# Rows normalised by VectorE directly behind their moments, in a fused attention and feed-forward kernel

**Trace summary.** One profiled execution on the slowest core, in us unless ns is written; L12 is line 12 of the kernel. 1 busy time (PEld: TensorE's weight loads), 2 busy tenths in 40 slices (PEclk: granted clock), 3 DMA queues, 4 the chain that ended last, 5 costly groups with the idle time before them and its releaser, 6 DMA issues.

```text
span 4385.7 us, 59116 instructions
## 1 busy us (share of the span) xinstructions
PE 3312.0 (76%) x21180; PEld 1748.2 (40%) x21180; DVE 2759.3 (63%) x6518; ACT 1540.9 (35%) x3108; POOL 1747.1 (40%) x2542
## 2 busy tenths in 40 slices
PE   5558876788768877688776887678886788778876
PEld 3323443343434444344343443344343443434324
DVE  6844584856749566584656747486583856749437
ACT  2214333333324433233333333333333333324342
POOL 2621262633526244261533515354261633526216
PEclk8779898899979998799888999889997898979887
DMA  2022101121020210202102111112101121020210
GB/s 61 1 60 65 37 4 37 34 65 37 3 64 7 65 37 3 70 1 65 37 3 71 39 39 28 37 34 65 37 3 37 34 65 37 3 70 1 71 24 10
DMA packets 96908, 160.62 MB, mean 37 GB/s; under 512 B 13904, under 2 KB 33232, under 8 KB 95568
## 3 DMA queue, kind: packets, MB, share of 16 engines
q1 hardware_dynamic: 94704, 155.76, 14.1%
q10 hardware_dynamic: 1888, 0.84, 0.1%
HBM read 81.05 MB, written 58.72 MB: 32 GB/s over the span
## 4 chain that ended last, share of the span: by engine, by line
PE 33%; DVE 27%; POOL 15%; issue 11%; ACT 7%; DMA 5%; SPq 1%; POOLq 0%; ACTq 0%; DVEq 0%; another core or an unknown queue 0%
DVE NM L1474 8%; POOL HQ L756 4%; PE PS L1003 3%; PE PS L814 3%; DMA BIG<-content_parts_d 3%; PE PS L1076 3%; PE PS L1138 3%; PE PS L849 3%; PE PS L944 2%; PE PS L850 2%; POOL SC L750 2%; ACT XN L1226 2%; DVE ST L1380 2%; PE PS L1135 2%; PE PS L832 2%
## 5 line engine op out<-in xcount | busy, mean ns | idle before, releaser
L1214 ACT ACTIVATE BIG<-PS 128x512 f32<-128x512 f32 (+3 forms) x1536 | 701.7, 489 | 1006.6 <-PE PS L850 1002.5
L1474 DVE TENSOR_REDUCE NM<-PS 128x1 f32<-128x512 f32 (+3 forms) x1536 | 798.8, 546 | 126.4 <-PE PS L835 93.2
L832 PE MATMUL PS<-BIG 128*128 128x512 f16 (+3 forms) x1536 | 486.2, 351 | 314.6 <-DVE NM L1474 226.8
L849 PE MATMUL PS<-BIG 128*128 128x512 f16 (+3 forms) x1536 | 519.6, 346 | 121.6 <-ACT BIG L1214 51.3
L680 POOL TENSOR_SCALAR_AFFINE_SELECT BIG<-BIG 128x512 f32<-128x512 f32 x256 | 181.8, 710 | 905.3 <-ACT BIG L1214 904.9
L1003 PE MATMUL PS<-WGU_hi,SC 128*128 128x352 f16 x2048 | 489.0, 330 | 60.6 <-DVE SC L1581 43.5
L850 PE MATMUL PS<-QX,KX 128*128 128x512 f16 (+3 forms) x1536 | 515.7, 343 | 0.0
L706 POOL TENSOR_TENSOR SC<-SC 128x512 f32<-128x512 f32 x128 | 162.1, 1266 | 770.3 <-DVE SC L1642 770.3
L832 PEld LDWEIGHTS PS<-BIG 128*128 128x128 f16 x1536 | 150.1, 99 | 577.8 <-DVE NM L1474 427.8
L750 POOL TENSOR_TENSOR SC<-SC 128x352 f16<-128x352 f32 x256 | 238.6, 932 | 336.8 <-DVE SC L1418 326.5
L814 PE MATMUL PS<-BIG,VB 128*32 128x512 f32 (+3 forms) x3072 | 354.9, 537 | 20.9 <-POOL BIG L680 20.8
(11 more groups left out here) (213 smaller groups left out, 6009.0 us busy)
## 6 DMA issues: line engine op xcount, KB each, us to landing
BIG<-rope_parts_d SPq DMA_DIRECT2D x192, 256.0 KB, 4.0
rope_parts_d<-SC SPq DMA_DIRECT2D x128, 256.0 KB, 2.4
BIG<-content_parts_d SPq DMA_DIRECT2D x128, 128.0 KB, 5.6
XU<-n_L_attn_a_hidden_states SPq DMA_DIRECT2D x8, 1024.0 KB, 6.4
content_parts_d<-SC SPq DMA_DIRECT2D x64, 128.0 KB, 2.6
XV<-XU SPq DMA_DIRECT2D x8, 1024.0 KB, 5.6
out_y<-XV SPq DMA_DIRECT2D x8, 1024.0 KB, 4.5
content_parts_d<-CLQ SPq DMA_DIRECT2D x32, 128.0 KB, 2.6
```

Of the source, the lines that this page charges most:

```text
L832: last = mm(o[:, 0:w], q[:, s, qt * P:(qt + 1) * P], kk[:, s, k0:k1], start=True, stop=not diagonal)
L849: mm(o[:, 0:q1 - q0], kk[:, s, kt * P:(kt + 1) * P], q[:, s, q0:q1], start=True, stop=False)
L1214: ac.activation(PT[:, n % 2, s, 0:q1 - q0], ring(u, kind)[:, 0:q1 - q0], ACT.Exp, scale=SCALE_B).then_inc(e_done, 1)
L1474: ve.tensor_reduce(out, o[:, 0:k1 - k0], AX.X, ALU.max, negate=True).then_inc(m_done, 1)
```

**Starting point.**

| what | value |
|---|---|
| median of 3 runs | 4370.8 us (4364.73 to 4382.8) |
| profiled execution, its span | 4387.45 us, 4385.7 us |
| busy: TensorE, VectorE, ScalarE, GpSimd | 76%, 63%, 35%, 40% |
| chain that ended last: TensorE, VectorE, GpSimd, ScalarE | 33%, 27%, 15%, 7% |
| of it the normalisation on ScalarE (ACT XN L1226) | 2% |
| of it the maxima on VectorE (DVE NM L1474) | 8% |

**Task.**

```python
def _layernorm(x, axis=-1, eps=1e-05):
    m = jnp.mean(x, axis=axis, keepdims=True)
    v = jnp.var(x, axis=axis, keepdims=True)
    return (x - m) / jnp.sqrt(v + eps)
...
x = x + _L0_attn_a_ref(_layernorm(x, axis=-1), ...)
x = x + _L0_ffn_ref(_layernorm(x, axis=-1), L0_ffn_w_gate, L0_ffn_w_up, L0_ffn_w_down)
x = x + _L0_attn_b_ref(_layernorm(x, axis=-1), ...)
x = x + _L0_ffn_ref(_layernorm(x, axis=-1), L0_ffn_w_gate, L0_ffn_w_up, L0_ffn_w_down)
```

**Modification.** The eight normalising instructions move from ScalarE to VectorE, where they follow the last instruction of `moments`. They are tensor_scalar instructions that multiply by one per-row value and add another. ScalarE no longer waits for the moments. Planned times: in `moments` with duration dt, the tiles are put at 10.2/12 to 11.6/12 of dt.

```diff
-            def normalise(xb):
-                act.wait_ge(moments_ready, 1)
-                for t in range(NT):
-                    ac.activation(XN[:, t, :], xb[:, t, :], ACT.Identity, bias=S8[:, 3, t:t + 1],
-                                  scale=S8[:, 1, t:t + 1]).then_inc(xn_ready, 1)
...
-                normalise(XU)
...
-                        normalise(xb)
...
-                normalise(XU)
...
                 ve.scalar_tensor_tensor(S8[:, 3, :], MV[:, :, 0], -1.0, S8[:, 1, :], ALU.mult,
                                         ALU.mult).then_inc(moments_ready, 1)
+                dve.wait_ge(moments_ready, 1)
+                for t in range(NT):
+                    yield t0 + dt * (10.2 + 0.2 * t) / 12
+                    ve.tensor_scalar(XN[:, t, :], xb[:, t, :], S8[:, 1, t:t + 1], S8[:, 3, t:t + 1], ALU.mult,
+                                     ALU.add).then_inc(xn_ready, 1)
```

**After the run.** Change in run time: +0.39%.

The change made the kernel slower by 0.4%: 4397.77 us (median of 6 runs, 4396.12 to 4403.53) against 4382.51 us (6 runs, 4364.73 to 4392.89), a ratio of 1.0039 with a 95% interval of 1.0020 to 1.0058. The medians lie 15 us apart; the ratio stands for 17 us.

The account below looks back on a forecast made before the run. The prediction bounded the gain by the normalisation's 2% of the chain, some 90 us. Heads 37 us minus ff on XV 12 us gave 25, with freed exponentials about 29: 4342 us, range 4305 to 4380 us.

Parts of the forecast that it names:

- the heads: Starts of the latents and att_a stages: 16 heads, each copy out of PSUM 2.3 us earlier, 37 us gained in all.
- ff on XU: Feed-forward beside group 2: later quantisation set against exponentials no longer queued behind 4.04 us of normalising on ScalarE; net zero.
- ff on XV: Feed-forward beside group 0, VectorE busy 18.50 of 20 us: 2.2 us of new work costs 1.5 us, eight times, 12 us.
- the few us for freed exponentials: Exponentials freed on ScalarE may add a few us, taking the gain from 25 to about 29 us.
- the head of latents: Start of latents: with ScalarE free, the copy out of PSUM starts near 679.0 instead of 681.29 us, 2.3 us earlier.
- `att_a` has the same head: Start of the att_a stage: claimed the same gain as at latents, 2.3 us each.
- The later quantisation: In ff, the first quantisation stands behind all eight normalising instructions on VectorE, 2.2 us instead of two tiles, about 1 us later.
- the instruction: Normalising tensor_scalar on VectorE: estimated 280 ns for 256 columns, 2.2 us for eight, from about 0.69 ns a column.
- its strongest way to a slower kernel: Two-operand instruction takes 420 ns, eight cost 3.4 us, both ff pay whole: 54 us against some 20 us gain, 4405 us.

**Why the prediction was wrong.**

It forecast 4342 us, 29 us below the 4370.8 us that three runs of the kernel before had shown; the kernel became slower by 0.4% (4397.77 against 4382.51 us in six runs each, ratio 1.0039, interval 1.0020 to 1.0058). So 12 us of the miss lie in the starting value, and the rest in the forecast of the change, which had the wrong direction.

**The main cause.** Both feed-forwards lost, and together they took back more than the other two normalisations gained. With only those of latents and att_a moved the kernel took 4364.14 us, ratio 0.9938, a gain of 27 us; with the two feed-forwards moved as well it ended 17 us above before. On XV the cost is VectorE's own time: moved alone, ratio 1.0040, a loss of 17.5 us. On XU it is TensorE's clock, for which the forecast had no term: moved alone, ratio 1.0016, a loss of 7 us. In the whole change that stage is 3.5 us longer, 1.8 us of it at its head and 1.95 us in 20 matmuls behind TensorE's new idle time, both at a granted clock near 0.5, and only 0.2 us by the later data (some 0.5 us come back by the end). Against the forecast the heads gave 27 us instead of 37, ff on XU took 7 instead of nothing, ff on XV 17.5 instead of 12, and the few us for freed exponentials, which made 25 into 29, did not show in the time. These four make some 26 of the 46 us between the forecast and the measured change; the other 20 us, little more than the intervals allow, appear only with all parts together, where the granted clock over the execution was 0.871 to 0.874 against 0.873 to 0.885 in the runs of the kernel before.

**Right in kind: the head of latents.** The prediction took 2.3 us off each, because ScalarE no longer writes XN when the first transposed pair has to be copied. The copy starts 2.00 us instead of 3.94 us after the first normalisation, and from the stage's first DMA to the first product with the transposed rows the head gained 1.9 us. With this part alone the kernel took 4369.6 us, ratio 0.9953, some 21 us; the forecast for it was 8 x 2.3 = 18 us. That these agree so well is partly luck: the stage became 3.7 us shorter (128.4 to 124.7 us), and 1.0 us of that was gained ahead of the head, where TensorE ran at 2.4 GHz in all six sequences and before in two of six.

**Wrong: "`att_a` has the same head".** Its stage didn't gain (111.6 to 111.9 us), where 2.3 us per sequence were forecast. The instructions match, the order around them doesn't. In the timeline before, TensorE's first and second transposes and the first copy:

```profile
950.43 1.09 PE L867 MATMUL PS<-IDF,XN 128*128 128x128 f32 x4 [3.84 <-ACT XN L1226]
...
953.62 0.58 ACT L1255 ACTIVATE XT<-PS 128x512 f32<-128x512 f32 x1
...
954.25 0.66 PE L867 MATMUL PS<-IDF,XN 128*128 128x128 f32 x4
```

And after:

```profile
947.40 0.94 PE L867 MATMUL PS<-IDF,XN 128*128 128x128 f32 x4 [3.42 <-DVE XN L1385]
...
948.38 0.60 ACT L1248 ACTIVATE XT<-PS 128x512 f32<-128x512 f32 x1 [3.70 <-PE PS L867]
...
950.99 0.66 PE L867 MATMUL PS<-IDF,XN 128*128 128x128 f32 x4
```

The copy comes 0.98 us instead of 3.19 us after the first transposes began, but the second transposes come 3.59 us after them instead of 3.82: TensorE has attention work to do between the pairs in its program, and the 2.2 us shrink to 0.2. With the earlier start, TensorE reached its products with the transposed rows 0.8 to 1.1 us earlier in the stage (mean of six), and lost that again by the end: the stage's time at 1.2 GHz rose from 8.7 to 12.5 us. With extra matmuls in both kernels, which brought it to 8.0 and 6.8 us, the stage was 1.1 us shorter after the change (112.5 to 111.4 us). So the step failed twice, in the order of work and in the clock.

**Wrong: ff on XU set at zero.** The later quantisation was to be paid by exponentials that no longer queue behind the normalisation. By the rows it was, to 0.2 us. The quantisation starts 2.60 us behind the first normalisation instead of 1.13, but GpSimd, which finishes the pair, no longer waits for a late exponential, and the first pair is ready 16.1 us instead of 15.9 us after the stage's first statistics. What the step lacked is TensorE's clock. Before, TensorE waited 5.64 us for an exponential, ran at a clock of 0.63 for the attention work behind it, and reached the first transposes just when the pair was ready. After, it did that work earlier, idled 7.58 us for the pair, and then ran the 20 matmuls from the first transposes on at 0.51 to 0.56 instead of 1.00: they took 5.11 us instead of 3.16 (mean of six sequences). The stage grew by 3.5 us (108.9 to 112.4), and its time at 1.2 GHz from 23.3 to 35.6 us. About half of the loss, 1.8 us, lies at the head of the stage, ahead of any normalisation. There the granted clock was 0.50 to 0.51 for 17 us in five of six sequences of the changed kernel, and 0.62 to 0.90 in those of the kernel before. With extra matmuls in TensorE's short waits at that point the clock there was 1.00, the stage of the changed kernel fell to 109.3 us, and its excess over the kernel before with the same matmuls was 1.8 us; the whole kernel then took 4385.07 us, ratio 1.0011 (0.9996 to 1.0026), against 0.9996 (0.9981 to 1.0011) for the kernel before with them. Why the half clock falls there more often after the change stays open: the stage ahead of it had the same order of work at its end, and only lengths and times had shifted. The Trainium skill, in "TensorE: Matmul & The Clock Gate", Part 1, section "What's actually happening", says that the gate judges activity on a time base of its own, which doesn't restart with the kernel. That one stage took 112.7 to 112.9 us in five sequences and 110.4 us in one, within one execution and with equal instructions, agrees with it and doesn't prove it.

**Right in kind, too small: ff on XV.** The 2.2 us of new work on a full VectorE were to cost 1.5 us per sequence. They are 2.68 us, in front of the attention's maxima in VectorE's program; TensorE's wait for one of these grew by 2.71 us (2.70 to 5.41), and the stage by 1.9 us (177.1 to 179.0). The loss measured alone is 17.5 us, where 12 were forecast.

**A term mis-sized in every stage: the instruction.** It was put at 280 ns from tensor_scalar with constants (346 ns for 352 columns, 456 for 512). With two operands per row it takes 408 ns for 256 columns, 334 ns from one to the next (2.67 us for eight). The prediction had named 420 ns as its strongest way to a slower kernel, with a price of 4405 us. The measured end lies 7 us below that, but not by that way: it priced eight at 3.4 us, paid whole in both feed-forwards, and they took 2.67 us and were paid so on XV alone. The Trainium skill, "VectorE: DVE Perf Modes", section "The perf-mode tier table", lists tensor_scalar on fp32 in SBUF at twice the base rate. The form with constants agrees in kind (456 ns for 512 columns against 690 ns for a tensor_tensor of that size in the kernel before); the form with per-row operands doesn't, at 408 ns against 406 ns for the statistics of the same tile.

**What to carry to other kernels.**

Moving work between engines isn't settled by which engine is less busy overall: take each stage in which the work occurs, and ask what stands behind it in the new engine's program and who waits for that. Here the two heads alone were a gain of 0.6%, and with the same edit in the two feed-forwards as well the kernel ended 0.4% above before. Work that a freed engine does earlier is no gain when its consumer then idles for a later step in program order: look for the next wait of that consumer, not only for the one that goes away. And ask what TensorE does right behind its new idle time: slow matmuls that were hidden behind a wait cost nothing, and the same slowness on the matmuls that the stage waits for cost 1.95 us here.

**What the runs showed of the hardware that was not expected.**

- A tensor_scalar with two per-row operands took 408 ns for 128x256 fp32 on VectorE, while one with constants took 342 to 346 ns for 352 columns: the form of the scalars went with a higher cost on fewer columns.
- The stage with the feed-forward on XU followed its half-clock time about as much as its own order of work: with the normalisation on ScalarE it took 110.8 us at a mean granted clock of 0.85 and 108.6 us at 0.89, in sequences of one execution with only latents and att_a moved; with all four on VectorE 112.7 us at 0.83 and 110.4 us at 0.89.
- Behind 7.6 us of idling, 20 matmuls took 4.7 to 5.3 us at a granted clock of 0.51 to 0.56 in the kernel after; the same ones took 3.2 us at 1.00 in the kernel before, where TensorE had worked for 5.6 us right ahead of them.
- Extra matmuls that compute nothing useful, 16 at the end of the stage with att_a and 3 at the head of the next, shortened the latter by 1.4 us in the kernel before and by 3.1 us in the kernel after. In the kernel before the whole time did not change (0.9996, 0.9981 to 1.0011): the stage that holds the 16 grew by 0.9 us (111.6 to 112.5), and the one with the feed-forward on XV by 0.6 us.
- The 48 runs of the kernel before lay between 4361.74 and 4397.46 us, and the granted clock over the execution between 0.885 and 0.873; the time fell by about 2.5 us for each 0.001 of clock.
